# A fused adaLN, gated scan and top-2 mixture of experts: payload filled without DMA, loads in pieces, some scales on VectorE

## The diff under test

x1 is written by DVE's residual straight into the payload ring, and the later readers take it from there. gb is spread over the partitions by a TensorE product with a column of the identity into the same PSUM bank that the residual has read, and ACT copies it into the ring (`spread_gb`, `copy_gb`). The ring has 10 groups instead of 8. w1 and w2 come in four pieces each, pads in ten pieces, shared between neighbouring pair regions. The Newton steps of the first three and the last four batches are done by DVE; the last four groups are batches of their own. The start of DVE's list and the order of the last groups on every engine are changed; the running count `seen` is added up by TensorE. The biases of the attention part have a semaphore apart from its weights.

```diff
-RING = 8
+RING = 10
...
-BATCHES = ((-1, (0, 1), ()), (-1, (2, 3, 4, 5), ())) + tuple(
-    (g + 1, tuple(f for f in (g + AHEAD, g + AHEAD + 1) if f < NG), (g, g + 1)) for g in range(0, NG, 2))
-CHOOSE_IN = {7: 0, 11: 1, 13: 2, 15: 3, 16: 4, 18: 5}
-PAIR_IN = {8: 0, 12: 1, 13: 2, 15: 3, 16: 4, 18: 5}
-PLACE_IN = {9: 0, 12: 1, 14: 2, 15: 3, 16: 4, 18: 5}
-TURNS = NG + 3
+BATCHES = ((-1, (0,), ()), (-1, (1, 2), ()), (0, (3, 4, 5), ())) + tuple(
+    (g + 1, tuple(f for f in (g + AHEAD, g + AHEAD + 1) if f < NG), (g, g + 1)) for g in range(0, NG - 4, 2)) + tuple(
+    (g, (), (g,)) for g in range(NG - 4, NG))
+QUICK = (0, 1, 2) + tuple(range(len(BATCHES) - 4, len(BATCHES)))
+CHOOSE_IN = {7: 0, 11: 1, 13: 2, 14: 3}
+PAIR_IN = {8: 0, 12: 1, 13: 2, 15: 3}
+PLACE_IN = {9: 0, 12: 1, 14: 2}
+NORM2_IN = [()] * 2 + [(g,) for g in range(NG - 5)] + [(NG - 5, NG - 4), (NG - 3,), (NG - 2,), (NG - 1,), ()]
+MOD2_IN = [()] * 3 + [(g,) for g in range(NG - 5)] + [(NG - 5, NG - 4), (NG - 3,), (NG - 2,), (NG - 1,)]
+TURNS = NG + 2
...
-SPAN = TOK + 2 * TW
-ROWS = PAIRS // 2 * SPAN
+SPAN = TOK + TW
+ROWS = (PAIRS // 2 + 1) * SPAN
+PAD_J = 3
 MID = (PAIRS - 1) / 2
+SEEN0 = SGT * PAIRS
...
+        def x1row(t):
+            return pay[:, slot(t // GT) * GT + t % GT, X10:X10 + D]
...
+        def scaled(eng, n):
+            if n in QUICK:
+                eng.wait_ge(quick_scales, QUICK.index(n) + 1)
+            else:
+                eng.wait_ge(slow_scales, sum(k not in QUICK for k in range(n + 1)))
...
-            sp.dma_start(w2f[:, :].rearrange("p (e c o) -> p e c o", e=E, c=HC),
-                         w2.rearrange("e (c p) o -> p e c o", p=P)).then_inc(w2_in, 16)
             sp.wait_ge(iota_done, 1)
-            for first in (0, P, TW + TOK, TW + TOK + P):
-                sp.dma_start(sorted_rows.rearrange("(j s) r -> s j r", s=SPAN)[first:first + P, :, :],
-                             padt[:, :].unsqueeze(1).to_broadcast([P, PAIRS // 2, ROW])).then_inc(pad_out, 16)
-            sp.wait_ge(setup_dve, DVE_GBROW)
-            sp.dma_start(mod_rows, modr[:, :]).then_inc(modrow_out, 16)
-            sp.wait_ge(modrow_out, 16)
-            for g in range(NG):
-                after(sp, scattered[slot(g)], uses(g) * (16 * GT))
-                for b in range(GB):
-                    src = mod_rows[g * GB + b:g * GB + b + 1, :]
-                    j = slot(g) * GT + b * (S // P)
-                    sp.dma_start(pay[:, j:j + S // P, GB0:GB0 + D],
-                                 src.to_broadcast([S // P, D]).partition_broadcast(P)).then_inc(pay_in[slot(g)], 16)
+            w2v = w2f[:, :].rearrange("p (e c o) -> p e c o", e=E, c=HC)
+            w1v = w1f[:, :].rearrange("p (e h) -> p e h", e=E)
+            pads = sorted_rows.rearrange("(j s) r -> s j r", s=SPAN)
+            pad_parts = [(first, j) for j in range(0, PAIRS // 2 + 1, PAD_J) for first in (0, P)]
+            for g in range(NG - 4):
                 sp.wait_ge(x1_ready, g + 1)
-                sp.dma_start(pay[:, tiles(g), X10:X10 + D], xs[:, g * GT:(g + 1) * GT, :]
-                             ).then_inc(pay_in[slot(g)], 16)
-                if g == NG // 2 + 1:
-                    sp.wait_ge(xn2_ready, NG // 2)
-                    for q in range(NG // 2):
-                        sp.wait_ge(pay_in[slot(q)], 16 * GB + 16)
-                    sp.dma_start(w1f[:, :].rearrange("p (e h) -> p e h", e=E), w1.rearrange("e d h -> d e h")
-                                 ).then_inc(w1_in, 16)
+                if g < 4:
+                    sp.dma_start(w2v[:, 2 * g:2 * g + 2, :, :], w2[2 * g:2 * g + 2, :, :].rearrange(
+                        "e (c p) o -> p e c o", p=P)).then_inc(w2_in[g], 16)
+                elif g < 8:
+                    e = 2 * (g - 4)
+                    sp.dma_start(w1v[:, e:e + 2, :], w1[e:e + 2, :, :].rearrange("e d h -> d e h")).then_inc(w1_in[g - 4], 16)
+                if 1 <= g <= len(pad_parts):
+                    first, j = pad_parts[g - 1]
+                    sp.dma_start(pads[first:first + P, j:j + PAD_J, :],
+                                 padt[:, :].unsqueeze(1).to_broadcast([P, PAD_J, ROW])).then_inc(pad_out, 16)
             sp.wait_ge(table_ready, 1)
-            sp.wait_ge(pad_out, 64)
+            sp.wait_ge(pad_out, 16 * len(pad_parts))
             for q in range(RING):
-                sp.wait_ge(scattered[q], 16 * GT * (NG // RING))
+                sp.wait_ge(scattered[q], 16 * GT * len(range(q, NG, RING)))
...
-                pool.wait_ge(pay_in[slot(g)], (uses(g) + 1) * (16 * GB + 16))
+                pool.wait_ge(gb_copied, g + 1)
                 for j in range(GT):
                     t = g * GT + j
                     pool.indirect_dma_start(sorted_rows, bass.IndirectOffsetOnAxis(idx[:, t:t + 1], 0),
...
             waiting = []
-            for turn in range(-1, TURNS):
+            for turn in range(NG):
                 for n, (end, _, _) in enumerate(BATCHES):
-                    if end == turn:
+                    if end == turn and n not in QUICK:
                         scales(n)
                 if turn in PLACE_IN:
                     waiting += range(FIRST[PLACE_IN[turn]], LAST[PLACE_IN[turn]] + 1)
-                for g in waiting[:2 if turn < NG - 1 else NG]:
+                for g in waiting[:2]:
                     scatter(g)
-                waiting = waiting[2 if turn < NG - 1 else NG:]
+                waiting = waiting[2:]
+            for g in waiting + list(range(FIRST[max(PLACE_IN.values()) + 1], NG)):
+                scatter(g)
...
+            def copy_gb(g):
+                act.wait_ge(gb_ready, g + 1)
+                after(act, scattered[slot(g)], uses(g) * (16 * GT))
+                act.activation(pay[:, tiles(g), GB0:GB0 + D].rearrange("p (b u) d -> p b u d", b=GB),
+                               bank[4][:, 0:GB * D].rearrange("p (b d) -> p b d", b=GB).unsqueeze(2).to_broadcast(
+                                   [P, GB, GT // GB, D]), ACT.Copy).then_inc(gb_copied, 1)
...
-            for turn in range(TURNS):
+            for turn in range(NG):
+                if turn >= 1:
+                    copy_gb(turn - 1)
                 if XN_ACT and turn + 3 < NG:
                     normalize(turn + 3)
                 if turn + 1 < NG:
                     gates(turn + 1)
-                if 0 <= turn - 3 < NG:
-                    modulate2(turn - 3)
+                for g in MOD2_IN[turn]:
+                    modulate2(g)
                 if turn + 2 < NG:
                     modulate(turn + 2)
-                if 0 <= turn - 2 < NG:
-                    normalize2(turn - 2)
-                if 0 <= turn - 3 < NG:
-                    payload(turn - 3)
-                if 1 <= turn <= NP:
-                    w_high(turn - 1, w2_in, w2f, w2hi, w2_hi)
-                if turn in CHOOSE_IN:
+                for g in NORM2_IN[turn]:
+                    normalize2(g)
+                for g in MOD2_IN[turn]:
+                    payload(g)
+                if 3 <= turn < 3 + NP:
+                    w_high(turn - 3, w2_in, w2f, w2hi, w2_hi)
+                if NG - NP <= turn:
+                    w_high(turn - (NG - NP), w1_in, w1f, w1hi, w1_hi)
+                if turn in CHOOSE_IN and turn < NG - 2:
                     exps(CHOOSE_IN[turn])
-                if 12 <= turn < 16:
-                    for n in range(2 * (turn - 12), 2 * (turn - 11)):
-                        w_high(n, w1_in, w1f, w1hi, w1_hi)
+            exps(NSG - 3)
+            modulate2(NG - 2)
+            payload(NG - 2)
+            normalize2(NG - 1)
+            copy_gb(NG - 1)
+            modulate2(NG - 1)
+            payload(NG - 1)
+            exps(NSG - 2)
+            exps(NSG - 1)
...
+                y = batch_cols(rstd, n)
+                seed = dve.tensor_scalar(y.bitcast(I32), mhv.bitcast(I32), -0.5, float(ROOT), ALU.mult, ALU.add)
+                if n not in QUICK:
+                    seed.then_inc(var_ready, 1)
+                    return
+                step(seed)
+                for _ in range(3):
+                    step(dve.tensor_tensor(df2, y, y, ALU.mult))
+                    step(dve.tensor_tensor(df2, df2, mhv, ALU.mult))
+                    step(dve.scalar_tensor_tensor(out=y, in0=df2, scalar=1.5, in1=y, op0=ALU.add, op1=ALU.mult))
+                dve.scalar_tensor_tensor(out=batch_cols(nmr, n), in0=tot, scalar=-0.5, in1=y, op0=ALU.mult, op1=ALU.mult
+                                         ).then_inc(quick_scales, 1)
...
-                xg = xs[:, g * GT:(g + 1) * GT, :]
-                dve.tensor_tensor(xg, bank[4][:, :].rearrange("p (t d) -> p t d", t=GT), xg,
-                                  ALU.add).then_inc(x1_ready, 1)
+                after(dve, scattered[slot(g)], uses(g) * (16 * GT))
+                dve.tensor_tensor(pay[:, tiles(g), X10:X10 + D], bank[4][:, :].rearrange("p (t d) -> p t d", t=GT),
```

(170 more changed lines are left out.)

103 lines of the change are left out of this document (43 added, 60 removed).

## The program it belongs to

```python
mod = (_silu(c) @ wmod).reshape(32, 6, 1, -1)
sa, ca, ga, sb, cb, gb = (mod[:, i] for i in range(6))
ga = (2 * (ga >= 0) - 1) * jnp.maximum(jnp.abs(ga), 0.25)   # gb likewise
h = _layernorm(x) * (1 + ca) + sa
g = sigmoid(h @ Wg.T + bg); a = sigmoid(h @ Wd.T + bd); v = h @ Wv.T + bv
s = scan(s_t = a_t * s_{t-1} + (1 - a_t) * v_t)             # along the sequence
x = x + ga * (s * g)                                        # x1
h = _layernorm(x) * (1 + cb) + sb
probs = softmax(h @ gate_w.T + gate_b); dense_gate = top 2 of probs, 0 elsewhere
y = relu(h @ w1[e] + b1[e]) @ w2[e] + b2[e]                 # every expert e
x = x + gb * sum_e(dense_gate[:, e] * y[e])
```

## Where the time went without the edit

| What | us |
|---|---|
| median of three runs | 531.79 |
| profiled execution, device time | 527.11 |
| span of the profiled execution | 525.3 |
| first scan on DVE starts | 27.62 |
| residual of the last group on DVE | 172.55 |
| first expert tile loads issued | 213.04 |
| DVE busy in the span | 441.3 (84%) |
| PE busy | 404.4 (77%) |
| ACT busy | 299.9 (57%) |
| POOL busy | 219.3 (42%) |

### Its profile

One profiled execution on the slowest core, in us unless ns is written; L12 is line 12 of the kernel. 1 busy time (PEld: TensorE's weight loads), 2 busy tenths in 40 slices (PEclk: granted clock), 3 DMA queues, 4 the chain that ended last, 5 costly groups with the idle time before them and its releaser, 6 DMA issues.

```text
span 525.3 us, 14610 instructions
## 1 busy us (share of the span) xinstructions
PE 404.4 (77%) x4162; PEld 333.9 (64%) x4163; DVE 441.3 (84%) x1184; ACT 299.9 (57%) x761; POOL 219.3 (42%) x333
## 2 busy tenths in 40 slices
PE   1765777959265451599999999999999999999860
PEld 1333555536144340389899889998898888888850
DVE  2599999998648747799999999999998999898960
ACT  1544999856285330376656666566665555555520
POOL 7203333077777777013344333443334333333331
PEclk9977999888767555699999999999999999999985
DMA  8999671016967444312233332333222222222210
GB/s 233 292 363 363 206 206 38 1 47 169 346 184 228 146 167 154 97 46 77 82 86 99 85 82 78 78 92 94 80 78 81 72 74 73 71 72 72 66 38 0
DMA packets 63831, 64.58 MB, mean 123 GB/s; under 512 B 6014, under 2 KB 55919, under 8 KB 63778
## 3 DMA queue, kind: packets, MB, share of 16 engines
q1 hardware_dynamic: 55664, 46.75, 32.6%
q0 software_dynamic: 7040, 16.93, 8.7%
q10 hardware_dynamic: 1074, 0.23, 0.2%
HBM read 31.63 MB, written 29.88 MB: 117 GB/s over the span
## 4 chain that ended last, share of the span: by engine, by line
PE 47%; DVE 18%; issue 12%; POOL 9%; DMA 6%; ACT 5%; SPq 1%; ACTq 1%; POOLq 0%; DVEq 0%
PE bank L1157 7%; PE bank L1158 7%; PE bank L1160 7%; PE bank L1141 6%; PE bank L1143 6%; PE bank L1142 6%; POOL sorted_rows L489 4%; PE bank L1153 3%; DMA xs<-in_L_ffn_w_dram 3%; DVE xs L968 2%; DVE st L711 2%; PE bank L1127 2%; DVE xn L746 2%; DMA bcol<-in_L_attn_bv_dram 1%; DMA sorted_rows<-pay,idx 1%
## 5 line engine op out<-in xcount | busy, mean ns | idle before, releaser
L508 POOL DMA_INDIRECT out_dram<-tg,midx x92 | 107.8, 1172 | 198.2 <-DVE tg L989 184.2
L653 ACT ACTIVATE xs<-bank,bcols 128x256 f32<-128x256 f32 x368 | 139.6, 490 | 32.2 <-PE bank L1143 31.1
L1157 PE MATMUL bank<-w2hi,xs 128*128 x736 | 122.7, 220 | 0.0
L1158 PE MATMUL bank<-w2hi,w2f 128*128 x736 | 122.5, 220 | 0.0
L970 DVE TENSOR_TENSOR w2f<-xs 128x1024 f16<-128x1024 f32 x92 | 112.7, 1225 | 3.2
L1160 PE MATMUL bank<-w2lo,xs 128*128 x736 | 101.7, 220 | 0.0
L1141 PE MATMUL bank<-xh,w1hi 128*128 128x256 f16 x368 | 100.8, 274 | 0.6 <-DVE xl L954 0.6
L1142 PE MATMUL bank<-xl,w1hi 128*128 128x256 f16 x368 | 100.8, 274 | 0.0
L1143 PE MATMUL bank<-xh,w1lo 128*128 128x256 f16 x368 | 100.7, 274 | 0.0
L1157 PEld LDWEIGHTS bank<-w2hi,xs 128*128 128x128 f16 x736 | 72.0, 98 | 1.3
L1158 PEld LDWEIGHTS bank<-w2hi,w2f 128*128 128x128 f16 x736 | 72.5, 98 | 0.0
(11 more groups left out here) (207 smaller groups left out, 684.8 us busy)
## 6 DMA issues: line engine op xcount, KB each, us to landing
xs<-sorted_rows SPq DMA_DIRECT2D x46, 260.0 KB, 2.8
sorted_rows<-padt SPq DMA_DIRECT2D x4, 2716.0 KB, 21.0
xs<-sorted_rows SPq DMA_DIRECT2D x47, 128.0 KB, 2.6
pay<-mod_rows SPq DMA_DIRECT2D x32, 128.0 KB, 5.0
pay<-xs SPq DMA_DIRECT2D x16, 256.0 KB, 5.4
xs<-in_L_ffn_w_dram SPq DMA_DIRECT2D x1, 2048.0 KB, 13.7
out_dram<-tg,midx POOLq DMA_INDIRECT x92
xs<-in_L_attn_x_dram SPq DMA_DIRECT2D x2, 512.0 KB, 7.1
```

The lines of the kernel that those rows point to most:

```text
L508: pool.indirect_dma_start(out_rows, bass.IndirectOffsetOnAxis(midx[k][:, t:t + 1], 0), yout[k][:, t, :], None, bounds_check=TOK - 1, oob_i ...
L653: ins = act.activation(hf[e][:, cc, :], bank[2 * e + cc // 2][:, (cc % 2) * TW:(cc % 2 + 1) * TW], ACT.Relu, bias=bcols[n % 2][:, e * HC + ...
L1157: pe.matmul(o[t], hh[n % 2][e][:, cc, t * P:(t + 1) * P], whi, start=False, stop=False)
L1158: pe.matmul(o[t], hl[n % 2][e][:, cc, t * P:(t + 1) * P], whi, start=False, stop=False)
```

## A guess before measuring

Only the first stage changes, so the shift of the last scatter's landing sets the time, the expert stage of some 310 us staying. Terms -13 - 2 - 4 + 4 + 10 + 10 = +5, taken as +2: 534 us, range 520 to 544.

## On the chip

New time over old: 1.0254, so slower.

The changed kernel takes 544.88 us (median of ten runs, 539.57 to 546.70) against 530.25 us (526.94 to 533.51) before: the ratio is 1.0254, interval 1.0211 to 1.0297, so it is slower by 14.6 us.

A forecast was written before the change was run, and what follows sets the result against it.

The forecast's parts named there:

- slower by over 1%: Outcome for the whole kernel's time, given chance 0.38, against 0.33 within 1% and 0.29 faster by over 1%.
- the residual of group 10 has to wait for a ring slot: First stage, VectorE: group 10's residual needs group 0's slot, VectorE being ready near 111 us; about +10 us.
- -13 for the idle time behind the load of w1: First stage, 122 to 160 us: VectorE idled 13.6 us; the load in pieces, four groups earlier, should hide; -13 us.
- -4 for dropped operations: First stage, VectorE: small operations dropped with the running count and the gate weights; rough estimate -4 us.
- +10 for Newton steps on VectorE: First stage: ten or so dependent steps of 0.18 us for each of four late batches, two batches more; +10 us.
- "+4" for copying gb on ScalarE: First stage, ScalarE full between 50 and 75 us: copy of 0.48 us a group over some eight groups; +4 us.
- "-2" for the start: Start of first stage: biases no longer awaited and POOL's latency gone, against Newton steps on VectorE; -2 us.
- should keep its length: Tail of 24 scatters: unchanged, since placing set 3 behind the last residual eats what the quick scales save.
- Part is slack elsewhere; I take +2: Final step for the first stage's shift: the terms' total of +5 us cut to +2 us for slack.
- the sum of +5: First stage, shift of the last scatter's landing: -13 - 2 - 4 + 4 + 10 + 10 = +5 us.
- The strongest way to the other side: ACT and PE catch up during the ring wait, ACT's copy is hidden; only load idle time and start count; about 520 us.

## Afterwards

### Why the prediction was right in direction and wrong in size

The prediction gave 534 us, 520 to 544, with "slower by over 1%" the likeliest of three outcomes, though 534 us itself lies within 1%. The change is slower, by 14.6 us, to 544.88 us, just above that range.

The cause is three delays that the change brings into the first stage, each in the list of an engine that paces it: VectorE waits for TensorE up to group 9 (11.1 us in the changed kernel's trace, 0.8 before), it waits 9.73 us for a slot of the payload ring at group 10, and GpSimd's last 24 scatters begin later after the last residual and take longer. With all three taken out (a ring of 12 groups instead of 10, gb brought by DMA again, TensorE's rank count of groups 10 and 11 moved ahead, VectorE's long instruction for w1lo moved behind the scatters) the kernel took 526.49 us instead of 544.88, slightly below the kernel before. The profiled executions, from which the moments below are read, differ by 19.2 us, more than the medians, and the shares of the delays in the 14.6 us are less sure than their sum.

The forecast's sum was +2 up to group 9, +3 from there to the last group, nothing behind it. Measured were +10.8, +2.0 and +7.5 us. Term by term:

- Rightly named: the residual of group 10 has to wait for a ring slot. Before, x1 stayed in its own buffer and a DMA moved it when the slot came free; now VectorE writes it there itself, and VectorE's list is what paces the stage. The forecast was +10 us, and VectorE idles 9.73 us there. With a ring of 12 groups in place of 10 (the same work, some buffers sharing room) the kernel took 535.79 us instead of 544.88, the largest gain of a single edit. But the wait did not reach the end whole: without it the residual of group 10 followed that of group 9 in 7.3 us instead of 16.0, and the five groups behind it took 60.0 us instead of 55.0.
- The middle met its number by luck: -13 for the idle time behind the load of w1, -4 for dropped operations, +10 for Newton steps on VectorE, together -7. From group 10's residual to group 15's it took 55.0 us instead of 62.8, 7.8 us less. Yet with the longer ring it took 60.0 us, and with all delays taken out 59.7: only some 3 us less than before, and the other 5 were the other engines catching up during the ring wait. The term that failed is the -13. VectorE's idle time in this stretch fell only from 15.2 to 11.6 and 11.4 us in these two kernels. In the kernel before, the load of 13.72 us ran while ScalarE waited 11.83 us for scales from GpSimd; it waited for w1 itself only 1.71 us more. In pieces the load was no longer waited for, but the wait for GpSimd's scales stayed: 9.15 us with the ring of 12. What the dropped operations gave was not measured alone.
- The front is a step that failed: "+4" for copying gb on ScalarE, "-2" for the start, so +2 up to group 9. It measured +10.8. The start lost 1.6 us instead of winning 2: the first scan came sooner, at 23.55 instead of 27.62 us, but the statistics and Newton steps of groups 3 to 5 now lie between it and the first residual, 35.0 us instead of 33.4. The other 9.2 us came in the nine groups after. The forecast looked for the cost on ScalarE at 0.48 us a group and left TensorE out: its added products stand ahead of the projections, and it was granted a mean clock of 0.73 between 50 and 75 us where it was 0.97. VectorE was busy as long as before (66.0 and 67.0 us), and the difference is its waits for TensorE, 11.1 instead of 0.8 us. With gb brought by DMA again and the rest kept, these waits were 1.9 us, the nine groups took 69.9 us (70.1 before), and the kernel took 538.58 us. Among four kernels with the same instructions up to there, the nine groups took from 74.1 us at a mean clock of 0.88 to 79.3 us at 0.82. So about 4 us are the price of carrying gb over TensorE and ScalarE, and up to 5 us go with the clock.
- The tail, missed as well: "should keep its length". It grew by 7.5 us. Placing set 3 (groups 10 and 11) behind the last residual ends 10.5 us after that residual, where the scales before took 7.2: TensorE counted that set's ranks only after group 14's transpositions. With that count moved ahead it was 7.2 us again. And the later row numbers let VectorE's 4.43 us instruction for w1lo fall into the scatters, one of which took 5.20 us instead of 0.96; with w1lo made after them the last 24 scatters took 29.1 us from first to last start instead of 33.3, and the kernel 541.71 us.
- "Part is slack elsewhere; I take +2": the sum of +5 was cut for slack without a row that showed any. There was slack, but between groups 10 and 15, where 5.0 of the 8.7 us of the ring wait were won back. Behind the last residual there was little: of the 3.3 us that the earlier rank count won there, some 2 were left at the last scatter.

The strongest way to the other side, that the ring wait is used for catching up and the copy is hidden, came half true: the catching up took place, the copy was not hidden, and of the idle time behind the load most stayed, with other waits in its place.

What each part costs alone stays open, as the single gains (9.1, 6.3, 6.7 and 3.2 us) add up to more than the 18.4 us together, and the intervals of the last three overlap that of the changed kernel.

### What to carry to other kernels

Taking a DMA out of a path can couple the engine that paces the kernel to a buffer that only a DMA waited for: before letting the pacing engine write into a ring, compare the time at which a slot is wanted again with the time at which its reader lets go, in the same trace. An engine that looks free on average (ScalarE 57%) may be full in the very stretch that gets the new work, and the engine that is then waited for may be another: here VectorE's waits named TensorE. A transfer that stands on the chain of waits with 13.72 us may have run beside another wait, so look how long its reader waited for it after everything else had come, here 1.71 us. And when work at the end shifts, look what long VectorE instruction may slide under GpSimd's scatters.

### What the runs showed of the hardware

- A VectorE subtraction of 128x4096 float32 into float16, both inputs in SBUF, held a scatter of GpSimd from 219.82 until 225.02 us; the same instruction in the kernel before began in the same instant as a scatter (208.85 and 208.84 us) and did not stretch it. The same overlap stood in four of the edited kernels, with scatters of 5.20, 4.03, 4.40 and 4.70 us; with the instruction moved behind the scatters none of the last 24 took over 0.98 us. The Trainium skill, page SBUF — State Buffer, section Who interferes with whom, reports of a probe that such a two-input operation, unlike a copy, did not stall a DMA of GpSimd; here it did, and the measurement decides.
- TensorE's clock differs between executions of the same instructions: 0.73, 0.80, 0.93 and 0.93 between 50 and 75 us in four kernels that are alike up to there. The granted clock of a stretch is a mean of two levels, 1.2 and 2.4 GHz (windows of 3 us in the changed kernel's trace read 0.50 and 1.00); there the projections of one group (six pieces) take 5.5 us at the lower and 2.8 us at the higher level, in alternate groups from 44 to 80 us.
- What tips the clock was not singled out. Before the first slow group TensorE had stood idle 1.75 us, waiting for the residual, and before the second slow one 1.15 us. The kernel with the earlier rank count had the same two pauses, and its projections took 4.54 and 2.84 us. In the kernel that spreads gb into another bank, where TensorE does not wait for the residual there, the clock fell as well (0.75).
